# Messages of an edge sweep shared between VectorE and ScalarE, with one load of start positions a step

### What does this kernel compute?

```python
for r in range(R):                       # 4 relations
    mask = (edge_type == r)[:, None]
    h = (x @ W[r]).reshape(N, H, D)      # 4 heads of 32
    e_src = jnp.einsum('ehd,hd->eh', h[src], attn_src[r])
    e_dst = jnp.einsum('ehd,hd->eh', h[dst], attn_dst[r])
    e = jax.nn.leaky_relu(e_src + e_dst, negative_slope=NEG_SLOPE)
    e_for_max = jnp.where(mask, e, -1e+30)
    e_max = jnp.maximum(jax.ops.segment_max(e_for_max, dst, num_segments=N), 0.0)
    e_exp = jnp.where(mask, jnp.exp(e - e_max[dst]), 0.0)
    e_sum = jax.ops.segment_sum(e_exp, dst, num_segments=N)
    alpha = e_exp / (e_sum[dst] + 1e-08)
    msg = alpha[:, :, None] * h[src]
    out = out + jax.ops.segment_sum(msg, dst, num_segments=N).reshape(N, H * D)
```

### Which lines change?

Of the eight tiles of weighted rows VectorE makes four, and ScalarE the other four by sixteen scaled copies (four tiles by four heads, 32 columns each) as the first stage of its tick; a new semaphore, `rest_done`, tells of these, and TensorE, GpSimd and the exponentials wait for it too. VectorE's messages move to the head of its tick. The three loads of start positions become one of ten values, behind the messages, out of a table that is filled ahead of the sweep and after each pass; its bounds checks are left out. `typed_quad` takes the place of a tile that is no longer needed.

```diff
+ROW_STARTS = 2 * HALF + 2
+
+
+def fill_starts(dve, starts, top_base, quad_base, filled):
+
+    rows = starts[:, :].rearrange("a (m k) -> a m k", k=ROW_STARTS)
+    tops, quads = top_base[:, :].rearrange("a (m k) -> a m k", k=HALF), quad_base[:, :].rearrange("a (m k) -> a m k", k=2)
+    dve.tensor_copy(rows[:, 0:M, 0:HALF], tops).then_inc(filled, 1)
+    dve.tensor_copy(rows[:, 1:M + 1, HALF:2 * HALF], tops).then_inc(filled, 1)
+    dve.tensor_copy(rows[:, 2:M + 2, 2 * HALF:ROW_STARTS], quads).then_inc(filled, 1)
...
+        starts, filled = mem.sb("starts", [1, (M + 2) * ROW_STARTS], I32), mem.sem("filled")
+        refilled = mem.sem("refilled")
...
-        typed_quad = mem.sb("typed_quad", [P, T])
+        typed_quad = r.neg_lo
...
             def reset(n, q):
                 pool.wait_ge(msg_done, n * M + (M + SLOTS))
+                pool.wait_ge(rest_done, n * M + (M + SLOTS))
...
                 act.wait_ge(msg_done, step + 3)
+                act.wait_ge(rest_done, step + 3)
                 act.wait_ge(place_done, free(step))
                 act.activation(power[k][:, :, :], fall[k][:, :, :], ACT.Exp, scale=-1.0).then_inc(exp_done, 1)
+
+            def messages(m, s, pair, step, q, c):
+                k = s % 2
+                act.wait_ge(exp_done, done(step))
+                act.wait_ge(seg_done, free(step))
+                for j in range(QE, G):
+                    for h in range(H3):
+                        part = slice(h * (P // H3), (h + 1) * (P // H3))
+                        last = act.activation(msg[k][:, j, part], rows[s][:, j, part], ACT.Copy, scale=power[k][:, j, h:h + 1])
+                last.then_inc(rest_done, 1)
...
-            sweep_loop(act, r, ((tag_copy_done, 2), (member_done, 4), (shift_in, 2), (apart_done, 2), (typed_done, 2), (fall_done, 2), (exp_done, 2)),
-                       [(2, members), (3, typed_hot), (1, copy_tags), (3, exps)],
+            sweep_loop(act, r, ((tag_copy_done, 2), (member_done, 4), (shift_in, 2), (apart_done, 2), (typed_done, 2), (fall_done, 2), (exp_done, 2), (rest_done, SLOTS)),
+                       [(4, messages), (2, members), (3, typed_hot), (1, copy_tags), (3, exps)],
...
                 pe.wait_ge(msg_done, step + (SLOTS + 1))
+                pe.wait_ge(rest_done, step + (SLOTS + 1))
...
+            dve.memset(starts[:, :], 0).then_inc(filled, 1)
...
+            dve.wait_ge(filled, 1)
+            fill_starts(dve, starts, top_base, quad_base, filled)
+            dve.wait_ge(filled, 4)
...
-            def top_starts(m, s, pair, step, q, c):
-                starts_of[2] = load_starts(nc, mybir.EngineType.DVE, top_base, m, 0, HALF, GX - GW)
-
-            def tall_starts(m, s, pair, step, q, c):
-                starts_of[3] = load_starts(nc, mybir.EngineType.DVE, top_base, m, 0, HALF, GX - GW)
-
-            def sum_starts(m, s, pair, step, q, c):
-                starts_of[4] = nc.values_load_multi_w_load_instructions(quad_base[0:1, bass.ds(m * 2, 2)], engines=[mybir.EngineType.DVE], min_val=0, max_val=NP - 1)[1]
+            def load_starts_of(row):
+                _, values = nc.values_load_multi_w_load_instructions(starts[0:1, bass.ds(row * ROW_STARTS, ROW_STARTS)],
+                                                                     engines=[mybir.EngineType.DVE], min_val=0, max_val=NP - 1,
+                                                                     skip_runtime_bounds_check_because="groups and nodes, wrapped by whole passes")
+                tops = [nc.s_assert_within(v, 0, GX - GW, skip_runtime_bounds_check_because="groups of nodes moved by whole passes")
+                        for v in values[0:2 * HALF]]
+                starts_of[2], starts_of[3], starts_of[4] = tops[0:HALF], tops[HALF:], values[2 * HALF:]
+
+            def load_row(m, s, pair, step, q, c):
+                load_starts_of(m)
+
+            def load_next(m, s, pair, step, q, c):
+                if isinstance(m, int) and m == M - 1:
+                    load_starts_of(M)
+
+            def load_last(m, s, pair, step, q, c):
+                if isinstance(m, int) and m == M - 1:
+                    load_starts_of(M + 1)
...
-                dve.tensor_tensor(msg[k][:, :, :].rearrange("p g (h c) -> p g h c", h=H3),
-                                  rows[s][:, :, 0:P].rearrange("p g (h c) -> p g h c", h=H3),
-                                  power[k][:, :, :].unsqueeze(3).to_broadcast([P, G, H3, P // H3]), ALU.mult).then_inc(msg_done, 1)
+                dve.tensor_tensor(msg[k][:, 0:QE, :].rearrange("p g (h c) -> p g h c", h=H3),
+                                  rows[s][:, 0:QE, 0:P].rearrange("p g (h c) -> p g h c", h=H3),
+                                  power[k][:, 0:QE, :].unsqueeze(3).to_broadcast([P, QE, H3, P // H3]), ALU.mult).then_inc(msg_done, 1)
...
+                fill_starts(dve, starts, top_base, quad_base, refilled)
+                dve.wait_ge(refilled, n * 3 + 3)
...
-                       [(2, top_starts), (2, first_maxima), (4, messages), (0, turned_hot), (3, tall_starts), (2, last_maxima), (3, make_tall), (1, scores), (4, sum_starts),
-                        (1, split), (1, mismatch), (3, make_hot), (3, gaps), (4, accumulate)], next_pass, next_cycle)
+                       [(4, messages), (2, load_row), (3, load_next), (4, load_last), (2, first_maxima), (0, turned_hot), (2, last_maxima), (3, make_tall),
+                        (1, scores), (1, split), (1, mismatch), (3, make_hot), (3, gaps), (4, accumulate)], next_pass, next_cycle)
```

More of the change, by code:

```diff
@@ L1805, in relation_sweep @@
             mem.sem, ("hot_t_done", "look_done", "mis_done", "own_done", "add_done", "score_done", "split_done", "tag_done", "tag_turn_done", "tag_copy_done", "spread_done", "best_done", "part_done", "member_done"))
-        (tall_order, tall_done, find_done, peak_done, known_done, gap_done, fall_done, exp_done, shift_in, apart_done, typed_done, hot_done, place_done, msg_done,
+        (tall_order, tall_done, find_done, peak_done, known_done, gap_done, fall_done, exp_done, shift_in, apart_done, typed_done, hot_done, place_done, msg_done, rest_done,
          seg_done, z_added, sum_added) = map(
             mem.sem, ("tall_order", "tall_done", "find_done", "peak_done", "known_done", "gap_done", "fall_done", "exp_done", "shift_in", "apart_done", "typed_done",
-                      "hot_done", "place_done", "msg_done", "seg_done", "z_added", "sum_added"))
+                      "hot_done", "place_done", "msg_done", "rest_done", "seg_done", "z_added", "sum_added"))
         (ticket, moved, cleared, made, pass_ticket, rung_back, window_moved, window_back, cycle_done, wiped, starts_set, starts_moved) = map(
@@ L1873, in gather @@
                 pool.wait_ge(msg_done, step + 1)
+                pool.wait_ge(rest_done, step + 1)
                 gather_rows(pool, rows[s], d["h_table"], idx[k], rows_in[s], ticket)
@@ L2190, in next_cycle @@
                 dve.wait_ge(starts_set, c * 3 + 6)
+                fill_starts(dve, starts, top_base, quad_base, filled)
+                dve.wait_ge(filled, c * 3 + 7)
                 dve.wait_ge(moved, c * (R + 2) + (2 * R + 8))
```

### What does the profiler show before the change?

The page is one execution under the profiler, slowest core; times in us unless marked ns, Lnnn a source line. Parts: engine busy times, 40 slices in busy tenths (PEclk is TensorE's granted clock), DMA queues, the critical chain, the costliest instruction groups (busy, mean ns, idle before and its releaser), DMA issues. The chain is left out here.

```text
span 2741.0 us, 48615 instructions
## 1 busy us (share of the span) xinstructions
PE 1895.8 (69%) x12113; PEld 1327.9 (48%) x12113; DVE 1755.4 (64%) x4707; ACT 1352.8 (49%) x2645; POOL 1337.1 (49%) x1337
## 2 busy tenths in 40 slices
PE   3888999977466766766799996356666666666653
PEld 1767877754344444544365563134444444444431
DVE  5777777775666766766733313366666666666668
ACT  2665666544533333332677672455555555555530
POOL 2777777755377777774201000354444444444412
PEclk9565555566666565565899997655555555565565
DMA  4443434435122222222757561522222222222100
GB/s 134 118 117 113 116 113 117 113 86 190 43 59 55 58 57 56 59 55 87 248 171 218 177 195 33 113 61 49 48 48 50 47 49 48 48 49 49 46 8 24
DMA packets 189383, 241.63 MB, mean 88 GB/s; under 512 B 89812, under 2 KB 139031, under 8 KB 189003
## 3 DMA queue, kind: packets, MB, share of 16 engines
q1 hardware_dynamic: 142667, 130.38, 16.1%
q0 software_dynamic: 46592, 109.98, 15.4%
HBM read 200.66 MB, written 39.56 MB: 88 GB/s over the span
## 5 line engine op out<-in xcount | busy, mean ns | idle before, releaser
L667 POOL DMA_INDIRECT rows<-h_table,idx x416 | 406.4, 977 | 448.9 <-DVE msg L2150 321.1
L667 POOL DMA_INDIRECT rows<-row_table,idx x416 | 400.3, 962 | 170.7 <-issue 131.5
L667 POOL DMA_INDIRECT kv<-kv_table,idx x416 | 393.7, 947 | 136.0 <-issue 129.9
L780 PE MATMUL ps_a<-key_hot,low_hot 128*128 128x396 bf16 (+1 forms) x832 | 328.1, 575 | 175.0 <-DVE grid L789 175.0
L1901 ACT ACTIVATE member<-ps_m 128x512 bf16<-128x512 f32 x312 | 186.2, 597 | 292.4 <-DVE best L2083 292.3
L1641 PE MATMUL ps<-t,counts 128*128 128x384 bf16 x1875 | 312.6, 331 | 23.8 <-DVE t L1654 17.7
L2083 DVE TENSOR_REDUCE best<-ps_m 128x2 f32<-128x512 f32 x312 | 196.1, 684 | 132.2 <-PE ps_m L1960 69.5
L1618 ACT ACTIVATE counts<-raw,scale 128x2560 bf16<-128x2560 uint8 (+1 forms) x105 | 228.8, 2197 | 95.3 <-PE ps L1641 90.6
L780 PEld LDWEIGHTS ps_a<-key_hot,low_hot 128*128 128x128 bf16 x832 | 108.0, 141 | 340.5 <-DVE grid L789 195.9
L770 ACT ACTIVATE low_hot<-apart 128x1024 bf16<-128x1024 f32 x104 | 109.9, 1057 | 327.3 <-PE ps_a L780 325.2
L1960 PE MATMUL ps_m<-tagged_t,spread 76*128 76x512 bf16 x312 | 160.7, 620 | 159.6 <-ACT member L1901 93.2
(11 more groups left out here) (371 smaller groups left out, 3358.8 us busy)
## 6 DMA issues: line engine op xcount, KB each, us to landing
raw<-a_bytes SPq DMA_DIRECT2D x90, 640.0 KB, 4.0
a_bytes<-grid SPq DMA_DIRECT2D x6, 1792.0 KB, 15.2
typed_row<-typed_row SPq DMA_DIRECT2D x52, 192.0 KB
a_bytes<-grid SPq DMA_DIRECT2D x6, 1408.0 KB, 13.4
kv<-kv_table,idx POOLq DMA_INDIRECT x416
rows<-row_table,idx POOLq DMA_INDIRECT x416, 2.5
rows<-h_table,idx POOLq DMA_INDIRECT x416
h_table<-out SPq DMA_DIRECT2D x20, 330.0 KB, 5.3
```

The costliest lines, as they stand in the source:

```text
L667: pool.indirect_dma_start(rows[:, j, :], None, table, bass.IndirectOffsetOnAxis(idx[:, j:j + 1], 0)).then_inc(rows_in, 16)
L780: last = pe.matmul(a.ps[u][:, 0:a.width], a.low_hot[k][:, (u * QE + j) * P:(u * QE + j + 1) * P], a.key_hot[k][u][:, j, :], start=j == 0, ...
```

### How long did it take before?

| quantity | value |
|---|---|
| median of 3 runs | 2734.6 us (2733.67 to 2740.53) |
| the profiled execution's own time | 2742.95 us |
| its span in the profile | 2741.0 us |
| busy in the span: TensorE, VectorE, ScalarE, GpSimd | 1895.8, 1755.4, 1352.8, 1337.1 us |
| granted TensorE clock, mean | 0.652 of full speed |

### What was expected?

The prediction took VectorE to bound the sweep's 52 steps: 2735 - 73 (VectorE's step some 1.4 us shorter) + 10 (ScalarE's chain) + 3 (table) = 2675 us, range 2630 to 2735, faster with 0.78.

### Did it help?

New time over old: 0.966, so faster.

The kernel after takes 2643.0 us (median of 4 runs, 2640.6 to 2646.0) against 2735.6 us before (4 runs, 2733.7 to 2740.5). The ratio is 0.966, with a 95% interval of 0.964 to 0.968: 93 us faster. The spans of the two profiled executions are 2741.0 and 2638.9 us, 102 us apart.

What follows compares the result with a forecast made beforehand.

Steps and rivals of the forecast that it cites:

- VectorE's program sets the step: In the relation layer's sweep of 52 steps, VectorE bounds, running almost without a gap, 15.9 us from step to step.
- the idle time ahead of the first maxima (`best`) and of the split of the scores (`tagged`) is the register loads: In VectorE's step before, loads of four and two values stand in gaps of 1.52 and 1.15 us.
- half of the message product is worth 0.6 us a step: In VectorE's step, removing half of the 1.22 us message product saves about 0.6 us a step.
- the loads would keep 1.5 to 2 us exposed of 2.7: Ten values loaded once behind VectorE's messages leave an estimated 1.5 to 2 us exposed a step, against 2.7 before.
- the sixteen copies by which ScalarE makes half of the messages take 3.7 us and fit, but cost 10 us through the chain of TensorE and tags: On ScalarE, copies of 0.23 us each, 3.7 us a step, fit; the chain through TensorE and tags costs 10 us.
- filling the table of start positions costs 3 us: Filling the table of starts adds 3 us to the kernel's time, by estimate.
- The strongest way to a slower kernel: Copies of 0.40 us, 6.4 us ahead of each step's members: ScalarE's chain sets 17.6 us steps, 2780 us; slower had 0.13.

### Why the direction was right, and where the sum was wrong

The main cause of the 93 us is the bounds checks that the change leaves out. In the kernel before, VectorE's sequencer loads ten start positions into registers in each step of the sweep over the edges, and then checks each by a register operation of 183 ns and an assertion of 23 ns, every 0.28 us. That is some 2.8 us a step, most of it in the open. With those checks alone left out of the kernel before, in its old order and with its three loads, it took 2654.5 us (0.970 of before, where the change reaches 0.966), and the step fell from 16.87 to 15.14 us, 1.73 of the 2.09 us. TensorE's granted clock was about the same, 0.60 and 0.61 of full speed in the sweep. With the checks put back into the kernel after it took 2805.5 us, slower than before. The single load behind the messages is worth the rest, and only without checks: with all the messages on VectorE, the single load and the new order of stages brought the step from 15.14 to 14.81 us.

**That VectorE's program sets the step: right, but not for the reason given.** The prediction took that program to run almost without a gap. In the kernel before VectorE was busy 67 us of 100, and 5.7 of the 16.87 us of a step were idle. What makes it VectorE's own program is that its sequencer's loads ended most of these gaps, and that the step moved when only the loads were changed: down by 1.73 us without the checks, up by 3.11 us when ten checks were put behind the single load. In the kernel after, ScalarE's next work behind the maxima (`member`) still waits for them (38.2 us in 400 us).

**That the idle time ahead of the first maxima (`best`) and of the split of the scores (`tagged`) is the register loads, whatever releaser the profile names: right.** The gap of 1.52 us that was put down to TensorE fell to 0.41 us when only the checks left. In the kernel before, the first maxima start 0.24 us after the last check, and the split 0.12 us after its own, in all of 40 steps. A releaser in brackets is inferred.

**That half of the message product is worth 0.6 us a step: wrong, and this is a step that failed.** The product did fall from 1.22 to 0.68 us, and the step gained nothing from it. With all the messages put back on VectorE, and the rest of the change kept, the kernel took 2637.6 us against 2643.0, so nothing was lost by it, and the first maxima started at the same 1.26 or 2.50 us from the start of the messages. The product and the load run side by side: the load starts 0.05 us ahead of the product, and the first maxima start 0.24 us after its end. The whole product, 1.22 us, lasts about as long as the quicker of the two loads with what follows it (1.26 us from the product's start); the half leaves the difference idle. The Trainium skill, in "Perfetto Trace Analysis", section "Sequencer Loop", says that a sequencer pushes an engine's instructions into a queue and carries out control instructions itself. By that rule a register load runs while the engine still works on what was queued before it; this trace agrees, since the first maxima follow a product of 1.22 us with 0.04 us of idle time, and one of 0.68 us with 0.58 us. The prediction counted the messages as hiding the load, and then counted the shortening of the same product in full.

**That the loads would keep 1.5 to 2 us exposed of 2.7: too much, the term that was mis-sized.** The prediction has no term for the checks that the change leaves out. Exposed were 0.58 and 1.82 us by turns, 1.20 in the mean. Leaving the turn of the loop aside, the gaps ahead of the first maxima, of the second and of the split added up to about 3.05 us before (1.52 to 1.92, 0.04 to 0.41, 1.15) and to 1.24 after: 1.8 us less where 0.7 to 1.2 were forecast, although the shortened product uncovers 0.53 us of the load. With whole messages on VectorE, so by the loads and the order of stages alone, the step was 2.06 us shorter than before, where product and loads together were to make it 1.4 us shorter (the two terms add up to 1.3 to 1.8). The price stood in the trace of before: the sequencer's rows of the load's line give 183 and 23 ns for each value.

**That the sixteen copies by which ScalarE makes half of the messages take 3.7 us and fit, but cost 10 us through the chain of TensorE and tags: the size of the copies right, the cost in another place and half as large.** Sixteen copies take 3.50 us, and ScalarE is busy 82 us of 100, where it was 53. In the loop's step no such cost shows (14.78 us with the copies, 14.81 without). It shows in the last steps, behind the loop: there the copies cost 4.8 us, as TensorE's sums wait for them, and 5.0 us when put alone into the kernel before, which became 0.33% slower by them (0.21 to 0.44%).

**That filling the table of start positions costs 3 us: about right.** VectorE needs 0.5 us to clear the table and 0.55 us for each of three fills, 2.2 us in all. Behind the sweep the kernels with the table take 93.4 to 93.6 us and those without 92.2 to 92.5, about 1.1 us more; what it costs ahead of the sweep can't be told from the other differences there.

**The strongest way to a slower kernel, copies of 0.40 us each: didn't happen.** They follow one another every 0.22 us (3.50 / 16). The step of 17.6 us that this way was to give doesn't follow from its own figures: 8.9 us of ScalarE's work and 6.4 us of copies are 15.3 us, less than the step of before.

That 2643 us lies in the forecast's range is in part luck. Some 31 us were credited to a product that brought none, and the loads, forecast at some 42 us (0.8 us in 52 steps), brought about 100. The two errors have opposite signs.

### What carries over to other kernels?

Before counting what a shorter instruction saves, look at what runs beside it in the sequencer: here a register load behind a long instruction was hidden by it, and came out into the open by just as much as that instruction was shortened (0.53 us). A loop that loads positions into registers should show its sequencer's rows by line: here the bounds checks took 2.8 us a step and the loads 1.22 us, and their price per value can be read before any change. Read it from the start of one check to the next, and not from their lengths (0.28 against 0.21 us). Where an instruction starts at the same distance from the end of a load's last check in every step, it is the load that it waits for, whatever releaser is named.

### What did the runs show of the hardware?

A load of ten register values from SBUF took 1.06 to 1.08 us when all its rows lay 48 bytes apart, and between 1.06 and 2.31 us, by turns, when they lay 40 bytes apart. Before, a load of four values from rows of 16 bytes took 0.344 us and one of two values from rows of 8 bytes 0.532 us, so fewer values can take longer. An estimate from these four: a group of four values that starts at a multiple of 16 bytes costs some 0.34 us, and any other value some 0.24 us by itself (two groups and two values 1.2 us, ten single values 2.4 us, against 1.06 and 2.31). What the sequencer does inside a load was not tried.

The turn of the loop costs VectorE about 3 us every fourth step, before and after: the idle time ahead of its first instruction in a turn is 3.02 to 3.30 us in the kernel after, and 4.40 to 4.75 us in the kernel before, where a checked load of four values stands in it too. It was not part of the change, and no run touched it.
